# A histogram whose high one-hots are made half by DVE and half by POOL

## The chip, the core and the metric

The kernel runs on one core of a Trainium2 chip. The metric is the device time of one execution in microseconds. The engines are named as in the profile: PE multiplies matrices (PEld loads its weights), DVE works element by element, ACT applies functions, POOL (GpSimd) here mostly issues indirect DMAs, SP issues the other DMAs.

## The reference

A graph with 12500 nodes of 64 features and 412500 edges (`src`, `dst`, an edge type out of 50, an edge weight) goes through two layers, each on a layer norm and with its result added to `x`:

```
h = max(layernorm(x), 0)
x = x + L0(h)    # softmax over the edges of a head, one weighted sum of normalised tail rows
h = max(layernorm(x), 0)
x = x + L1(h)    # two hops: score of an edge from head, tail and relation,
                 # leaky relu, softmax by head, weighted sum of tail rows, residual, L2 norm
```

Every sum and softmax goes by the head of an edge (`src`). The kernel therefore sorts the edges by head first, and for the sort it needs a histogram: how many edges each of the 12500 heads has. The change is in that histogram alone.

## The kernel before

The 412500 edges lie as 128 partitions by 3232 columns, a column being a *tile* of 128 edges, and eight tiles a *group*; that makes 404 groups (`IN_GROUPS`). A head number is split in its low seven bits (`lo_bf`, 0 to 127) and the rest (`hi_bf`, 0 to 97, of `HEAD_TILES` = 98 blocks), both kept as bf16, one number per edge.

The program has these stages, one after the other: loading and splitting, the histogram (lines 719 to 740), prefix sums, the sort (each edge's rank, and an indirect DMA that scatters its record, lines 755 to 840 and 502 to 515), layer one with an indirect gather (line 525), and two hops of layer two with indirect gathers (line 543).

In the histogram DVE makes, for each group `grp`, two tables of one-hots. `one_hot_lo` (line 722) compares 0..127 with the low numbers of eight tiles, a 128 x 1024 table in `oh_lo[b]`; `one_hot_hi` (line 728) compares 0..97 with their high numbers, 128 x 784 in `oh_hi[b]`. Both are one `tensor_tensor` with two inputs in SBUF, the row of numbers `iota_bf` and a slice of `lo_bf` or `hi_bf`, each broadcast. PE then multiplies, tile by tile, the one by the other (line 1301), and all 3232 products add up in one PSUM bank, which holds the count of each head.

What sets the order: `hist_oh` counts the groups that DVE has made, and PE waits for it; `hist_mm` counts the groups that PE has multiplied. The tables have two buffers (`b` is the group's number modulo 2), so DVE starts on a group when PE has done the one two before it (`at_least(dve, hist_mm, grp - 1)`). The loop is `rounds(engine, IN_ROUNDS, hist_round)`: two groups in each round, the first and the last round written out and the rest in a hardware loop. POOL has nothing to do in the histogram: after its constants (lines 479 to 499) it waits for `blank_done`, and then for the first positions of the sort (`dest_ready`).

Of the kernel before, what the change touches and what calls it, by code (L numbers as in the profile page):

```python
# [28 lines left out]
ALU = mybir.AluOpType  # L29
# [3 lines left out]
P = 128  # L33
# [3 lines left out]
HEAD_TILES = -(-NODES // P)  # L37
# [3 lines left out]
GROUP = 8  # L41
PAIRS = GROUP // 2
HALF = GROUP // 2
TAB = 7
TAB_STEPS = HEAD_TILES // TAB
assert TAB * TAB_STEPS == HEAD_TILES and TAB_STEPS % 2 == 0
UNROLL = 2
DEPTH = 4
IN_GROUPS = -(-PER_PART // (GROUP * DEPTH)) * DEPTH
# [11 lines left out]
W0 = D + 2  # L61
WINDOW = HALF * W0
NEG = -1.5e38
# [4 lines left out]
def at_least(engine, sem, value):  # L68

    if isinstance(value, int) and value <= 0:  # L70
        return
    engine.wait_ge(sem, value)


def rounds(engine, count, body):

    body(0)
    with engine.Fori(1, count - 1) as i:
        body(i)
    body(count - 1)  # L80


def build(nc, x_d, src_d, dst_d, type_d, weight_d, beta_d, eps_d, rel_d, fcw_d, fcb_d, out_d):
# [12 lines left out]
    with ctx:  # L96
        def sb(name, shape, dt=F32):
            return ctx.enter_context(nc.sbuf_tensor(name, shape, dt))
# [4 lines left out]
        def sem(name):  # L103
            return ctx.enter_context(nc.semaphore(name))
# [6 lines left out]
        iota_bf = sb("iota_bf", [P, P], BF16)  # L111
# [28 lines left out]
        A_ACC = A_TJ + TILES  # L140
        A_P = A_ACC + (HEAD_TILES + HALF - 1) * W0
        A_V = A_P + HEAD_TILES * RELS
# [4 lines left out]
        def part(at, size, dt=F32):  # L147
            v = arena[:, at:at + size]
            return v if dt == F32 else v.bitcast(dt)
# [9 lines left out]
        tile_of = part(A_TJ, TILES, I32)[0:1, :]  # L159
        acc = part(A_ACC, (HEAD_TILES + HALF - 1) * W0)  # L160
        acc3 = acc[:, 0:HEAD_TILES * W0].rearrange("p (t c) -> p t c", c=W0)
# [19 lines left out]
        hi_bf = part(S_HI, IN_TILES // 2, BF16)  # L181
# [5 lines left out]
        def take(size, dt=F32):  # L187
            nonlocal at
            v = part(at, size, dt)
            at += size  # L190
            return v

        oh_lo = [take(GROUP * P // 2, BF16) for _ in range(2)]
        oh_hi = [take(GROUP * HEAD_TILES // 2, BF16) for _ in range(2)]
# [8 lines left out]
        pos_lo = take(GROUP, I32)  # L203
        pos_hi = take(GROUP, I32)
        pad8 = take(GROUP)
        dest_f = take(GROUP)
        dest8 = [take(GROUP, I32) for _ in range(DEPTH)]
        hist = take(HEAD_TILES)
# [43 lines left out]

        stg = [part(A_T + n * TAB * ROW, TAB * ROW).rearrange("p (m r) -> p m r", r=ROW) for n in range(2)]
        emb_t = [part(A_T + (2 + n) * TAB * P, TAB * P)[0:D + 1, :] for n in range(2)]
        assert A_T + 4 * TAB * P <= A_END

# [10 lines left out]
        blank_done = sem("blank_done")  # L267
        hist_oh = sem("hist_oh")
        hist_mm = sem("hist_mm")
        to_pe = sem("to_pe")  # L270
        from_pe = sem("from_pe")
        tile_i_ready = sem("tile_i_ready")
# [66 lines left out]
        IN_ROUNDS = IN_GROUPS // UNROLL  # L339
# [32 lines left out]
        def _(sp):  # L372
# [55 lines left out]
            for p in (1, 2):  # L428

                for n in range(TAB_STEPS):  # L430
                    sp.wait_ge(tab_staged[p], n + 1)
                    sp.dma_start(hop_d[n * TAB * P:(n + 1) * TAB * P, :].rearrange("(m p) r -> p m r", p=P),
                                 stg[n % 2]).then_inc(tab_out[p][n % 2], 16)
# [34 lines left out]
        def _(pool):  # L468
            g = indirect = nc.gpsimd
# [28 lines left out]
            link(g.iota(tile_no_i[:], pattern=[[1, BLOCKS]], base=0, channel_multiplier=BLOCKS))  # L498
            g.memset(fcwa[:, D:D + 1], 0.0).then_inc(const_ready, 1)


            pool.wait_ge(blank_done, 16)

# [151 lines left out]
        def _(dve):  # L655
            v = nc.vector
# [64 lines left out]
            def one_hot_lo(b, first):  # L721
                return v.tensor_tensor(oh_lo[b].rearrange("p (s c) -> p s c", s=GROUP),  # L722
                                       iota_bf[:].unsqueeze(1).to_broadcast([P, GROUP, P]),
                                       lo_bf[:, bass.ds(first, GROUP)].unsqueeze(2).to_broadcast([P, GROUP, P]),
                                       ALU.is_equal)

            def one_hot_hi(b, first):
                return v.tensor_tensor(oh_hi[b].rearrange("p (s c) -> p s c", s=GROUP),  # L728
                                       iota_bf[:, 0:HEAD_TILES].unsqueeze(1).to_broadcast([P, GROUP, HEAD_TILES]),
                                       hi_bf[:, bass.ds(first, GROUP)].unsqueeze(2).to_broadcast([P, GROUP, HEAD_TILES]),  # L730
                                       ALU.is_equal)

            def hist_round(i):
                for b in range(2):
                    grp = 2 * i + b
                    at_least(dve, hist_mm, grp - 1)
                    one_hot_lo(b, grp * GROUP)
                    one_hot_hi(b, grp * GROUP).then_inc(hist_oh, 1)
            rounds(dve, IN_ROUNDS, hist_round)
            dve.wait_ge(hist_mm, IN_GROUPS + 1)  # L740
            link(v.tensor_copy(hist, banks[6][:, 0:HEAD_TILES]))
# [234 lines left out]
            def sums(p):  # L976
# [18 lines left out]
                def add(grp, b):  # L995
                    _, tiles = nc.values_load_multi_w_load_instructions(
                        tile_of[:, bass.ds(grp * GROUP, GROUP)], engines=[mybir.EngineType.DVE], min_val=0,
                        max_val=HEAD_TILES - 1, skip_runtime_bounds_check_because="clamped when made")
                    for h in range(2):
                        dve.wait_ge(summed[p], 2 * grp + h + 1)  # L1000
                        at_least(dve, added[p], 2 * grp + h)
                        to = acc[:, bass.ds(tiles[HALF * h] * W0, WINDOW)]
                        v.tensor_tensor(to, to, banks[2 * b + h][:, 0:WINDOW], ALU.add).then_inc(added[p], 1)  # L1003
# [106 lines left out]
            def hop(p):  # L1110
# [50 lines left out]
                def add_ops(c, g):  # L1161

                    grp = CHUNK_GROUPS * (c - 1) + g
                    _, tiles = nc.values_load_multi_w_load_instructions(
                        tile_of[:, bass.ds(grp * GROUP, GROUP)], engines=[mybir.EngineType.DVE], min_val=0,
                        max_val=HEAD_TILES - 1, skip_runtime_bounds_check_because="clamped when made")
                    if g == 0:

                        at_least(dve, added[p], 2 * CHUNK_GROUPS * (c - 1))
                        to = acc[:, bass.ds(tiles[0] * W0, D + 1)]  # L1170
                        v.tensor_scalar(to, to, rescale[:], None, ALU.mult).then_inc(rescaled[p], 1)
                        dve.wait_ge(rescaled[p], c)
                    for h in range(2):
                        dve.wait_ge(summed[p], 2 * grp + h + 1)
                        at_least(dve, added[p], 2 * grp + h)
                        to = acc[:, bass.ds(tiles[HALF * h] * W0, WINDOW)]
                        v.tensor_tensor(to, to, banks[2 + h][:, 0:WINDOW], ALU.add).then_inc(added[p], 1)
                        yield
# [57 lines left out]
            for p in (1, 2):  # L1236
# [4 lines left out]
                for n in range(TAB_STEPS):  # L1241
                    b = n % 2
                    dve.wait_ge(tab_mm[p], n + 1)
                    for m, count in ((0, 4), (4, TAB - 4)):
# [3 lines left out]
                        ins = v.tensor_copy(p_tab[:, first_rel:first_rel + count * RELS].rearrange("p (m c) -> p m c", m=count),  # L1248
                                            both[:, :, RELS:2 * RELS])
# [19 lines left out]
        def _(pe):  # L1269
# [27 lines left out]
            def hist_round(i):  # L1297
                for b in range(2):
                    pe.wait_ge(hist_oh, 2 * i + b + 1)
                    for s in range(GROUP):  # L1300
                        ins = t.matmul(count, oh_lo[b][:, s * P:(s + 1) * P],
                                       oh_hi[b][:, s * HEAD_TILES:(s + 1) * HEAD_TILES],
                                       start=False, stop=False, skip_group_check=True)
                    ins.then_inc(hist_mm, 1)
            rounds(pe, IN_ROUNDS, hist_round)
            t.matmul(count, zeros_bf[:], zeros_bf[:, 0:HEAD_TILES], start=False, stop=True,
                     skip_group_check=True).then_inc(hist_mm, 1)
# [80 lines left out]
            def add_window(window, tiles, h, one_hot, right, width):  # L1388

                first = tiles[HALF * h]  # L1390
                t.matmul(window[:, 0:WINDOW], zeros_bf[:], zeros_wide[:, 0:WINDOW], start=True, stop=False,  # L1391
# [23 lines left out]
            for p in (1, 2):  # L1415
                pe.wait_ge(tab_ready[p], 1)

                for n in range(TAB_STEPS):
                    b = n % 2
                    pe.wait_ge(tab_emb[p], n + 1)  # L1420
                    at_least(pe, tab_copied[p], n - 1)
                    for m in range(TAB):
                        ins = t.transpose(banks[2 * b + m // 4][:, (m % 4) * P:(m % 4 + 1) * P], stg[b][:, m, :],
                                          identity[:])
# [3 lines left out]
                    for m in range(TAB):  # L1428
                        ins = t.matmul(banks[4 + 2 * b + m // 4][:, (m % 4) * 2 * RELS:(m % 4 + 1) * 2 * RELS],  # L1429
                                       emb_t[b][:, m * P:(m + 1) * P], ab[:], start=True, stop=True)  # L1430
# [108 lines left out]
```

## Time and profile before

| | us |
|---|---|
| median of 3 runs (19379.93 to 19393.37) | 19388.02 |
| span of the profiled execution, first to last instruction | 19368.7 |
| what lies between this span and the median | 19.3 |
| histogram, DVE's first to PE's last instruction (334 to 1151) | 817 |
| sort, POOL's first scatter to its last (1180 to 5325) | 4145 |

The profiled execution is told by its span alone; its own time as the runs are timed, launch and end included, is not on the page. The page gives, in this order, the busy share of each engine, the same in 40 equal slices of the span (a digit is a tenth of a slice, so the histogram is most of the second and third slice), the chain of work that ended last, and groups of equal instructions. Rows of a timeline read: start and duration in us, engine, line, operation, output and inputs, and in brackets how long the engine stood idle before, and for whom.

### The profile page before, as it was taken

The page shows a single profiled execution, that of the slowest core. Times are in us where ns is not written, and L with a number is a line of the kernel's source. Part 1 is how long each engine was busy: PE and PEld are TensorE (multiplying, and loading weights), DVE is VectorE, ACT ScalarE, POOL GpSimd, SP SyncE. Part 2 cuts the span into 40 slices and gives each one's busy share as a digit, 9 for nine tenths or more (in the row PEclk, how much of TensorE's full clock was granted, in tenths as well). Part 3 has the DMA queues.
Part 4 walks back from the last instruction along what each step waited for, and adds up shares of the span by engine and source line. Part 5 has one row for each costly group of instructions (what it writes and reads, how often), then busy time and mean ns, then how long its engine had stood idle before and what let it go on. Part 6 is the DMA issues. An engine that isn't in the chain of part 4 may idle for free.

```text
span 19368.7 us, 258341 instructions
## 1 busy us (share of the span) xinstructions
PE 11680.4 (60%) x63013; PEld 11009.6 (57%) x63014; DVE 9954.5 (51%) x29402; ACT 3376.3 (17%) x12184; POOL 13057.3 (67%) x13237
## 2 busy tenths in 40 slices
PE   1456777666613333333326777778774777777775
PEld 0346666555513333333326777777774777777775
DVE  4986666666652222222234555555553555555554
ACT  0011111111111111111111111121111211111111
POOL 0047777777727777777746777777773777777774
PEclk9986555666655555555555555555555555555555
DMA  0000000000011111111133333333343333333334
GB/s 28 0 1 2 2 2 2 2 2 2 2 42 25 25 25 25 25 25 25 25 44 90 103 103 101 103 102 102 103 100 67 102 102 103 103 103 102 103 103 83
DMA packets 1513278, 1068.07 MB, mean 55 GB/s; under 512 B 1205931, under 2 KB 1243563, under 8 KB 1511467
## 3 DMA queue, kind: packets, MB, share of 16 engines
q0 software_dynamic: 422912, 552.71, 13.2%
q1 hardware_dynamic: 1089580, 505.15, 9.9%
q8 instruction: 460, 7.54, 0.2%
q14 instruction: 326, 2.67, 0.0%
HBM read 799.49 MB, written 257.43 MB: 55 GB/s over the span
## 4 chain that ended last, share of the span: by engine, by line
POOL 51%; issue 30%; DVE 8%; DMA 5%; PE 3%; another core or an unknown queue 1%; DVEq 1%; POOLq 1%; ACT 0%; SPq 0%
POOL arena L543 33%; POOL arena L525 16%; DMA sorted_records<-arena 4%; DVE arena L722 3%; POOL sorted_records L509 2%; PE bank L1395 1%; PE bank L1350 1%; DVE arena L784 1%; PE bank L1429 0%; DMA arena<-hop_table,idx_c 0%; DVE arena L816 0%; PE bank L1321 0%; DVE arena L813 0%; DVE arena L807 0%
## 5 line engine op out<-in xcount | busy, mean ns | idle before, releaser
L543 POOL DMA_INDIRECT arena<-hop_table,idx_c x6656 | 6588.7, 990 | 2578.2 <-issue 2027.5
L509 POOL DMA_INDIRECT sorted_records<-arena x3232 | 3160.9, 978 | 2157.9 <-DVE arena L816 1296.2
L1395 PEld LDWEIGHTS bank<-arena 128*128 128x128 f32 x19968 | 4535.7, 332 | 0.1
L1395 PE MATMUL bank<-arena 128*128 128x65 f32 (+1 forms) x19968 | 4514.1, 406 | 0.0
L525 POOL DMA_INDIRECT arena<-xn_table,idx x3328 | 3303.5, 993 | 1353.3 <-issue 1013.9
L1456 PE MATMUL bank<-arena 128*128 x13312 | 2998.3, 416 | 302.1 <-DVE arena L1126 302.1
L1456 PEld LDWEIGHTS bank<-arena 128*128 128x128 f32 x13312 | 2933.3, 333 | 336.5 <-issue 336.5
L1391 PE MATMUL bank<-zeros_wide,zeros_bf 128*128 128x264 bf16 x2496 | 1032.3, 414 | 3320.4 <-issue 2762.2
L645 ACT ACTIVATE arena<-arena 128x64 f32<-128x64 f32 x6656 | 1679.4, 335 | 5899.9 <-DVE arena L1137 5851.2
L1391 PEld LDWEIGHTS bank<-zeros_wide,zeros_bf 128*128 128x128 bf16 x2496 | 462.3, 185 | 3460.4 <-issue 2874.7
L1003 DVE TENSOR_TENSOR arena<-arena,bank 128x264 f32 x832 | 357.4, 430 | 3336.7 <-PE bank L1395 3336.7
L1350 PE MATMUL bank<-arena 128*128 128x98 f32 x6464 | 1706.9, 413 | 430.7 <-DVE arena L792 430.7
L1350 PEld LDWEIGHTS bank<-arena 128*128 128x128 f32 x6464 | 1420.3, 304 | 516.9 <-DVE arena L792 510.1
L1149 DVE TENSOR_TENSOR arena<-bank,arena 128x400 f32<-128x400 f32 x832 | 475.8, 572 | 2063.7 <-DMA arena<-hop_table,idx_c 2062.8
L1126 DVE TENSOR_SCALAR arena<-bank,iota_col 128x1024 f32<-128x1024 bf16 x832 | 1067.4, 1283 | 857.7 <-PE bank L1439 845.1
L607 ACT ACTIVATE arena<-arena 128x64 f32<-128x64 f32 x3328 | 839.2, 334 | 3509.5 <-DMA arena<-xn_table,idx 3502.6
L784 DVE SCALAR_TENSOR_TENSOR arena<-bank,arena,earlier 128x128 f32<-128x128 f32 (+1 forms) x3232 | 1123.1, 416 | 3.7 <-PE bank L1321 3.7
L722 DVE TENSOR_TENSOR arena<-iota_bf,arena 128x1024 bf16<-128x1024 bf16 x808 | 1060.8, 1313 | 14.8 <-DMA sorted_records<-arena 14.8
L1137 DVE TENSOR_TENSOR arena<-iota_row,hl_s 128x1024 f32<-128x1024 f32 x832 | 1015.1, 1220 | 0.0
L1439 PE MATMUL bank<-identity_bf,hl_c 128*128 128x128 bf16 x6656 | 877.9, 313 | 162.5 <-issue 135.5
L1439 PEld LDWEIGHTS bank<-identity_bf,hl_c 128*128 128x128 bf16 x6656 | 822.0, 165 | 171.1 <-issue 168.5
L728 DVE TENSOR_TENSOR arena<-iota_bf,arena 128x784 bf16<-128x784 bf16 x808 | 856.9, 1061 | 0.0
(260 smaller groups left out, 10795.4 us busy)
## 6 DMA issues: line engine op xcount, KB each, us to landing
gathered_rows<-arena SPq DMA_DIRECT2D x832, 256.0 KB
arena<-gathered_rows SPq DMA_DIRECT2D x832, 256.0 KB
arena<-hop_table,idx_c POOLq DMA_INDIRECT x6656
arena<-xn_table,idx POOLq DMA_INDIRECT x3328, 2.4
sorted_records<-arena POOLq DMA_INDIRECT x3232, 2.1
hop_table<-arena SPq DMA_DIRECT2D x28, 448.0 KB, 3.0
sorted_records<-arena SPq DMA_DIRECT2D x1, 6656.0 KB, 17.1
arena<-sorted_records SPq DMA_DIRECT2D x1, 6656.0 KB, 18.4
```

What stands on the lines that cost most here:

```text
L509: g.indirect_dma_start(out=sorted_d, out_offset=bass.IndirectOffsetOnAxis(ap=dest8[k][:, s:s + 1], axis=0), in_=rec8[k][:, 4 * s:4 * s + 4 ...
L525: g.indirect_dma_start(out=rows[k][:, s * D:(s + 1) * D], out_offset=None, in_=xn_d, in_offset=bass.IndirectOffsetOnAxis(ap=idx8[k][:, s:s ...
L543: indirect.indirect_dma_start(out=rows[k][:, s * ROW:(s + 1) * ROW], out_offset=None, in_=hop_d, in_offset=bass.IndirectOffsetOnAxis(ap=id ...
L645: ins = a.activation(rhs[b][:, s * W0:s * W0 + D], back[k][:, s * D:(s + 1) * D], ACT.Copy, scale=rhs[b][:, s * W0 + D:s * W0 + D + 1])
L722: return v.tensor_tensor(oh_lo[b].rearrange("p (s c) -> p s c", s=GROUP), iota_bf[:].unsqueeze(1).to_broadcast([P, GROUP, P]), lo_bf[:, ba ...
L784: ins = v.scalar_tensor_tensor(junk[s][:, 0:width], banks[1 + h][:, (s % 4 + 1) * P - width:(s % 4 + 1) * P], rec8[k][:, 4 * s:4 * s + 1], ...
L1126: v.tensor_scalar(oh_t[b], banks[4 + b][:].bitcast(BF16), iota_col[:], None, ALU.is_equal).then_inc(oht_ready[p], 1)
L1350: ins = t.matmul(banks[4 + h][:, (s % 4) * HEAD_TILES:(s % 4 + 1) * HEAD_TILES], lo_t[b][:, s * P:(s + 1) * P], counts[q % 2], start=True, ...
L1391: t.matmul(window[:, 0:WINDOW], zeros_bf[:], zeros_wide[:, 0:WINDOW], start=True, stop=False, skip_group_check=True)
L1395: ins = t.matmul(in_window(window, tiles[s], first, n, width), one_hot[:, s * P:(s + 1) * P], right[:, s * W0:s * W0 + width], start=False ...
L1439: ins = t.transpose(banks[4 + g % 2][:].bitcast(BF16)[:, s * P:(s + 1) * P], hl_c[:, g * GROUP + s:g * GROUP + s + 1].to_broadcast([P, P]) ...
L1456: ins = t.matmul(banks[b][:, s * RELS:(s + 1) * RELS], oh_t[b][:, s * P:(s + 1) * P], p_tab[:, bass.ds(tiles[s] * RELS, RELS)], start=True ...
```

## The change

DVE now makes the high one-hots of the first four tiles of each group only (`SHARE`), as one `tensor_tensor` of 128 x 392. POOL makes those of the other four, one `tensor_scalar` of 128 x 98 each, which compares the row 0..97 with one number per partition. [...] PE waits for both makers (`hist_oh` and `hist_oh_pool`). POOL, like DVE, waits for `hist_mm` of two groups before, and counts `hist_begun` between two waits.

```diff
--- before.py
+++ after.py
@@ -41,6 +41,7 @@
 GROUP = 8
 PAIRS = GROUP // 2
 HALF = GROUP // 2
+SHARE = 4
 TAB = 7
 TAB_STEPS = HEAD_TILES // TAB
 assert TAB * TAB_STEPS == HEAD_TILES and TAB_STEPS % 2 == 0
@@ -203,6 +204,7 @@
         pos_lo = take(GROUP, I32)
         pos_hi = take(GROUP, I32)
         pad8 = take(GROUP)
+        hi8 = [take(GROUP) for _ in range(2)]
         dest_f = take(GROUP)
         dest8 = [take(GROUP, I32) for _ in range(DEPTH)]
         hist = take(HEAD_TILES)
@@ -267,6 +269,10 @@
         blank_done = sem("blank_done")
         hist_oh = sem("hist_oh")
         hist_mm = sem("hist_mm")
+        hist_oh_pool = sem("hist_oh_pool")
+        cols_ready = sem("cols_ready")
+        hist_begun = sem("hist_begun")
+        pool_cols = sem("pool_cols")
         to_pe = sem("to_pe")
         from_pe = sem("from_pe")
         tile_i_ready = sem("tile_i_ready")
@@ -499,6 +505,28 @@
             g.memset(fcwa[:, D:D + 1], 0.0).then_inc(const_ready, 1)
 
 
+            pool.wait_ge(cols_ready, 1)
+
+            def pool_columns(grp, b):
+                g.tensor_copy(hi8[b], hi_bf[:, bass.ds(grp * GROUP, GROUP)]).then_inc(pool_cols, 1)
+
+            def hist_round(i):
+                for b in range(2):
+                    grp = 2 * i + b
+                    at_least(pool, hist_mm, grp - 1)
+                    pool.sem_inc(hist_begun, 1)
+                    pool.wait_ge(pool_cols, grp + 1)
+                    pool.sem_inc(hist_begun, 1)
+                    for s in range(SHARE, GROUP):
+                        ins = g.tensor_scalar(oh_hi[b][:, s * HEAD_TILES:(s + 1) * HEAD_TILES], iota_bf[:, 0:HEAD_TILES],
+                                              hi8[b][:, s:s + 1], None, ALU.is_equal)
+                        if s == GROUP - 2 and not (isinstance(grp, int) and grp == IN_GROUPS - 1):
+                            at_least(pool, hist_oh_pool, grp)
+                            pool_columns(grp + 1, 1 - b)
+                    ins.then_inc(hist_oh_pool, 1)
+            pool_columns(0, 0)
+            rounds(pool, IN_ROUNDS, hist_round)
+
             pool.wait_ge(blank_done, 16)
 
             def scatter_round(i):
@@ -735,7 +763,11 @@
                     grp = 2 * i + b
                     at_least(dve, hist_mm, grp - 1)
                     one_hot_lo(b, grp * GROUP)
-                    one_hot_hi(b, grp * GROUP).then_inc(hist_oh, 1)
+                    v.tensor_tensor(oh_hi[b][:, 0:SHARE * HEAD_TILES].rearrange("p (s c) -> p s c", s=SHARE),
+                                    iota_bf[:, 0:HEAD_TILES].unsqueeze(1).to_broadcast([P, SHARE, HEAD_TILES]),
+                                    hi_bf[:, bass.ds(grp * GROUP, SHARE)].unsqueeze(2).to_broadcast([P, SHARE, HEAD_TILES]),
+                                    ALU.is_equal).then_inc(hist_oh, 1)
+            dve.sem_inc(cols_ready, 1)
             rounds(dve, IN_ROUNDS, hist_round)
             dve.wait_ge(hist_mm, IN_GROUPS + 1)
             link(v.tensor_copy(hist, banks[6][:, 0:HEAD_TILES]))
@@ -1297,6 +1329,7 @@
             def hist_round(i):
                 for b in range(2):
                     pe.wait_ge(hist_oh, 2 * i + b + 1)
+                    pe.wait_ge(hist_oh_pool, 2 * i + b + 1)
                     for s in range(GROUP):
                         ins = t.matmul(count, oh_lo[b][:, s * P:(s + 1) * P],
                                        oh_hi[b][:, s * HEAD_TILES:(s + 1) * HEAD_TILES],
```

The three engines' loops, as they stand in the program. First DVE before, the start of the hardware loop of the histogram (`ISA` and `REGISTER_ALU` rows are the queue's own register work for the waits and addresses):

```order
L78 UNCONDITIONAL_BRANCH
L78 ISA
L722 ISA [waits hist_mm]
L722 TENSOR_TENSOR arena<-iota_bf,arena 128x1024
L728 ISA
L728 TENSOR_TENSOR arena<-iota_bf,arena 128x784
```

and DVE now, the same place:

```order
L79 UNCONDITIONAL_BRANCH
L79 ISA
L750 ISA [waits hist_mm]
L750 TENSOR_TENSOR arena<-iota_bf,arena 128x1024
L766 ISA
L766 TENSOR_TENSOR arena<-iota_bf,arena 128x392
```

The second table of a group is half as wide; the number of DVE's instructions and its wait are the same. Next POOL before, from the last constants to the first scatters of the sort:

```order
L497 IOTA iota_col_i 128x1 [waits pool_step]
L498 IOTA tile_no_i 128x26 [waits pool_step]
L499 MEMSET fcwa 64x1 [waits pool_step]
L509 DMA sorted_records<-arena 425984x4 [waits blank_done,dest_ready]
L509 DMA sorted_records<-arena 425984x4 x7
```

and POOL now, the hardware loop that stands between these two, its first group and the wait of its second:

```order
L79 UNCONDITIONAL_BRANCH
L79 ISA
L518 REGISTER_ALU [waits hist_mm]
L521 TENSOR_SCALAR arena<-iota_bf,arena 128x98 [waits pool_cols]
L521 TENSOR_SCALAR arena<-iota_bf,arena 128x98 x2
L511 ISA [waits hist_oh_pool]
L511 COPY arena<-arena 128x8
L521 TENSOR_SCALAR arena<-iota_bf,arena 128x98
L518 REGISTER_ALU [waits hist_mm]
```

POOL has five instructions in each group that read SBUF, four compares and a copy, ahead of the sort's scatters in its queue. Last PE before, the hardware loop of the histogram's products:

```order
L78 ISA
L1301 MATMUL bank<-arena 128x98 [waits hist_oh]
L1301 MATMUL bank<-arena 128x98 x7
L1299 REGISTER_ALU
L1301 MATMUL bank<-arena 128x98 [waits hist_oh]
```

and PE now:

```order
L79 ISA
L1334 MATMUL bank<-arena 128x98 [waits hist_oh_pool,hist_oh]
L1334 MATMUL bank<-arena 128x98 x7
L1331 REGISTER_ALU
L1334 MATMUL bank<-arena 128x98 [waits hist_oh_pool,hist_oh]
```

The first product of each group waits for a second engine now; the products are the same.

## Rows read from the trace of the kernel before

**Rows 1.** The page: the span, and its 40 slices for DVE and POOL.

```profile
span 19368.7 us, 258341 instructions
...
DVE  4986666666652222222234555555553555555554
...
POOL 0047777777727777777746777777773777777774
```

**Rows 2.** Busy time by stretch: the histogram, then the sort.

```profile
core 0: us, PE busy (x) PEld busy (x) DVE busy (x) ACT busy (x) POOL busy (x), PEclk, DMA share, GB/s
334.00:1151.00 817.00, 337.27 (x3233) 251.37 (x3233) 816.07 (x808) 0.00 (x0) 0.00 (x0) 1.00 0.00 0
1164.00:5271.00 4107.00, 2780.44 (x16065) 2479.77 (x16065) 2828.33 (x16439) 756.05 (x2009) 3119.47 (x3191) 0.61 0.03 2
```

**Rows 3.** PE's group of the histogram: busy, mean ns, idle before it.

```profile
L1301 PE MATMUL bank<-arena 128*128 128x98 bf16 x3232 | 337.2, 281 | 495.1 <-DVE arena L728 495.1
```

**Rows 4.** Timeline of the histogram: start, duration in us, engine, line.

```profile
701.20 1.39 DVE L722 TENSOR_TENSOR arena<-iota_bf,arena 128x1024 bf16<-128x1024 bf16 x1
...
701.50 0.83 PE L1301 MATMUL bank<-arena 128*128 128x98 bf16 x8 [1.19 <-DVE arena L728]
702.33 1.14 DVE L728 TENSOR_TENSOR arena<-iota_bf,arena 128x784 bf16<-128x784 bf16 x1
703.22 1.39 DVE L722 TENSOR_TENSOR arena<-iota_bf,arena 128x1024 bf16<-128x1024 bf16 x1
...
709.28 1.39 DVE L722 TENSOR_TENSOR arena<-iota_bf,arena 128x1024 bf16<-128x1024 bf16 x1
```

**Rows 5.** By line, DVE's one-hots over both stages: min/median/max ns.

```profile
L722 DVE TENSOR_TENSOR arena<-iota_bf,arena x808: 1218/1227/1579, 333.6 to 5284.6; 128x1024 bf16<-128x1024 bf16 x162
L722 DVEq FUSED_REGOPS  x796: 57/69/100, 336.6 to 5241.4; - x199
...
L728 DVE TENSOR_TENSOR arena<-iota_bf,arena x808: 967/972/1329, 334.7 to 5285.8; 128x784 bf16<-128x784 bf16 x162
```

**Rows 6.** Timeline of POOL at the program's start, DVE still idle.

```profile
3.01 0.31 POOL L487 MEMSET earlier<- 128x256 f32 x1
3.40 0.29 POOL L488 TENSOR_SCALAR_AFFINE_SELECT earlier<-earlier 128x128 f32<-128x128 f32 x1
3.75 0.20 POOL L490 MEMSET lower_of<- 128x128 f32 x1
```

**Rows 7.** Timelines of POOL and DVE in the first gather.

```profile
6003.48 0.94 POOL L525 DMA_INDIRECT arena<-xn_table,idx  x1 [0.30 <-issue]
6004.73 1.84 POOL L525 DMA_INDIRECT arena<-xn_table,idx  x1 [0.30 <-issue]
...
6004.53 1.23 DVE L990 TENSOR_TENSOR arena<-iota_row,arena 128x1024 f32<-128x1024 f32 x1
```

**Rows 8.** Timelines of POOL and DVE early in the sort.

```profile
1182.80 0.97 POOL L509 DMA_INDIRECT sorted_records<-arena  x1 [0.30 <-issue]
1184.08 1.68 POOL L509 DMA_INDIRECT sorted_records<-arena  x1 [0.30 <-issue]
...
1183.35 0.43 DVE L763 COPY arena<-arena 128x32 f32<-128x32 f32 x1
...
1183.69 1.22 DVE L722 TENSOR_TENSOR arena<-iota_bf,arena 128x1024 bf16<-128x1024 bf16 x1
1184.83 0.16 DVE L813 SCALAR_TENSOR_TENSOR arena<-arena 128x8 f32<-128x8 int32 x1
1184.90 0.97 DVE L728 TENSOR_TENSOR arena<-iota_bf,arena 128x784 bf16<-128x784 bf16 x1
```

**Rows 9.** By line, POOL's scatter and DVE's record copy: min/median/max ns.

```profile
L509 POOL DMA_INDIRECT sorted_records<-arena x3232: 971/972/1991, 1180.0 to 5324.0; - x191
...
L763 DVE COPY arena<-arena x404: 176/181/432, 1164.2 to 5284.3; 128x32 f32 x132, 128x32 f32<-128x32 f32 x3
```

## The prediction

> **What bounds the kernel now.** I read the page first, then the busy time by stretch, then the timelines. On the page DVE's slices are full (9) from the second to the start of the third, and POOL's show 0 and 4 there, while later POOL's stand at 7 and DVE's at 2 to 6 [rows 1]. That early stretch is the histogram, 334 to 1151 us: DVE is busy 816.07 of 817 us, PE 337.27, POOL not at all [rows 2]. PE stands idle 495.1 us there behind the high one-hots [rows 3], so DVE sets the pace. The timeline gives that pace: a low table starts at 701.20, the high one at 702.33, the next low one at 703.22, and four groups later one starts at 709.28, so a group takes 8.08 / 4 = 2.02 us, and 404 of them 816 us [rows 4]. PE's eight products begin 0.3 us after the next low table and take 0.83 us, well inside.
>
> What follows the histogram is late by what it is late. The sort starts from its counts, and is then paced by POOL's scatters, 3232 of them from 1180.0 to 5324.0, 1.28 us each [rows 9], so a faster DVE or PE there ends nothing earlier; PE's granted clock, 1.00 (2.4 GHz) in the histogram and 0.61 in the sort, between its two levels [rows 2], matters to neither sum. A microsecond in the histogram is a microsecond of the kernel. The sum is made on the span of 19368.7 us and carried over to the median, 19388.0, which lies 19.3 above it.
>
> **What the change takes from DVE.** The low table has 1024 elements and a median of 1227 ns, the high one 784 and 972 ns [rows 5]: 255 ns for 240 elements, 1.06 ns each. 392 elements fewer are 0.417 us, so DVE alone would need 2.02 - 0.42 = 1.60 us a group. Its start-to-start times give 1.13 - 0.89 = 0.24 us for the same 240 elements [rows 4], nearly the same. If nothing else counted, 404 x 0.417 = 168 us would go. PE would still be hidden: 0.83 us of products and some tenths of waiting are less than 1.60.
>
> **What it adds on POOL.** Five instructions a group that read SBUF and write it: four compares of 98 elements and a copy of 8. The trace has no compare of POOL. Nearest is the AFFINE_SELECT of 128 elements, one input, one output: 0.29 us [rows 6]. The compare has 30 elements fewer and one more operand, the number per partition; I take 0.29 for each of the five, 1.46 us a group. From below: a MEMSET, which reads nothing, takes 0.31 us for 256 elements and 0.20 for 128, 0.86 ns an element, so 0.20 - 30 x 0.00086 = 0.17 us for 98, 0.87 us a group. From above: chained instructions start 0.35 us apart (3.40 to 3.75), 1.75 us a group, and two pieces of queue work of 0.07 us as on DVE [rows 5] make it 1.89.
>
> Since POOL has no other work in this stretch, 1.46 us beside DVE's 1.60 would cost nothing. The question is whether the two can run beside each other, and there the trace speaks, though not with a compare. In the first gather POOL's indirect DMA takes 0.94 us, but the one that starts at 6004.73 takes 1.84 [rows 7]. It began while DVE's L990 ran, a `tensor_tensor` with both inputs in SBUF, started at 6004.53. The 0.90 us too much end at 6005.63, 1.10 us after DVE's start, where its 1024 elements have been read (1024 x 1.06 ns = 1.09 us). The DMA in front of it, begun at 6003.48 and still running at 6004.40, is not longer, so it is the start of a POOL instruction, where it reads its indices, that DVE holds up. In the sort the very instruction that fills the histogram, L722, does it: the scatter begun at 1184.08 takes 1.68 us instead of 0.97; the 0.71 us end at 1184.79, again 1.10 us after L722's start at 1183.69 [rows 8, 9]. POOL gets its turn there before DVE's next table, L728 at 1184.90. And DVE can stand behind POOL: its copy L763, 181 ns in the median, took 0.43 us at 1183.35 and ended at 1183.78, when the scatter begun at 1182.80 was through (0.97 us) [rows 8, 9].
>
> In the histogram DVE runs nothing but such two-input tables, without a gap. So each of POOL's five starts meets one, and waits. POOL gets in between two tables, that is twice in a group; it falls behind, DVE runs to the end of its two buffers and waits for PE, and only then do POOL's other three run without hindrance. In these terms a group costs DVE's time and POOL's one after the other: 1.60 + 5 x 0.29 = 3.06 us, 1.04 more than 2.02. PE's products (0.83 us) fall beside POOL's next group. 404 x 1.04 = 420 us: 19388 + 420 = 19808 us.
>
> The ends of this case: with 0.17 us an instruction 1.60 + 0.87 = 2.47, +182, 19570; with 1.89 us on POOL 3.49, +594, 19982; and if each of four changes of hands in a group costs the 0.04 us that lie between the two engines' turns in the sort (1184.79 to 1184.83), 3.65, +658, 20046.
>
> Whether DVE's tables wait for a running compare as POOL waits for them is not in a row; I take it that they do, as DVE's copy does. The Trainium skill (SBUF — State Buffer, Who interferes with whom) says that a DVE instruction with two SBUF inputs and a GpSimd instruction that reads SBUF exclude each other, and that the one that comes first keeps the port pair for all of its duration; by that rule the sum is one after the other to the full, +420 us; the rows show no more of it than POOL's side and the copy's.
>
> The 0.29 us is a duration on POOL, and its rows start further apart. The Trainium skill (Perfetto Trace Analysis, GPSIMD Engine Instruction) says that spans on GpSimd are unreliable and that spacing should be used; by it the sum would take 0.35 us five times, 1.60 + 1.75 = 3.35, or +537 us, 19925. That spacing holds a wait on a semaphore that the compares don't have, so I keep 0.29 and the 0.35 for the upper end.
>
> PE's new wait holds back the eight products queued behind it, and DVE and POOL wait for these two groups later; that chain is in the sum, since POOL's turn and PE's 0.83 us fall beside each other. POOL's own waits hold back the sort's scatters, which start from the finished counts anyway. DVE's one increment ahead of the loop and POOL's first copy, once each, cost nothing that can be seen.
>
> **The rivals.**
> - Only POOL is held up, DVE never. Then DVE needs 1.60 us a group, two of POOL's five fit between its tables, three run while DVE waits: 1.60 + 3 x 0.29 = 2.47, +182 us, 19570; with 0.17 each 1.60 + 0.51 = 2.11, +36, 19424. For it: L722, begun at 1183.69 with the scatter of 1182.80 still running, took its usual 1.22 us [rows 5, 8]; but a scatter reads at its start, not to its end. Against: DVE's copy waits.
> - Faster: a compare holds the port so briefly, or its reading runs so far ahead, that the tables hide it. Then DVE paces at 1.60 and POOL's 1.46 + 0.14 fits just within: -168, 19220. It decides for a gain as long as POOL's share, waits included, stays under 2.02. Against it are the 0.90 and 0.71 us of rows 7 and 8.
> - POOL is the bound by itself, without any waiting: it needs over (2.02 - 0.14) / 5 = 0.38 us an instruction, a third above the row. At 0.45 us it would be 2.39 a group, +149, 19537.
> - Something between: 1.94 to 2.10 us a group, no difference.
>
> **How the numbers follow.** One after the other 0.73; only POOL held up 0.12; POOL by itself 0.03; between 0.04; faster 0.08. Within 0.2%, 39 us, is what a measurement of this kernel hardly tells from no change, 0.10 us a group. So slower 0.88, same 0.04, faster 0.08. The time is that of the likeliest, 19808, whose own range is 19570 to 20046. The range that holds 8 in 10 goes down to the low end of the first rival, 19424, and up to 20060, a little above the dearest case.
>
> **What will show it.** Right: the histogram lasts some 1240 us instead of 817; PE's idle time before its products is released by POOL; DVE is idle behind PE about as long as POOL's three free compares take; POOL's first compares of a group, or DVE's tables beside them, are longer than those that run alone. Half right: DVE's tables keep 1.23 and 0.56 us, and only POOL's rows are stretched. Wrong: the low tables start 1.6 us apart, POOL's five rows take 0.3 us each beside them, and all that follows begins 168 us earlier. The sort, the gather and the hops should keep their lengths.

## The result, and the profile after

The changed kernel takes 19889.7 us in the median (19885.6 to 19898.6), the kernel before 19389.0 in the same comparison: a ratio of 1.0259, 95% interval 1.0244 to 1.0273, so 501 us slower. The forecast was 19808, within 19424 to 20060.

The page of the changed kernel, against [rows 1]: the span, and the slices of DVE and POOL.

```profile
span 19885.9 us, 262974 instructions
...
DVE  2556666666664222222223555555554555555554
...
POOL 3997777777754777777773777777773777777774
```

A slice is 484 us before (497 now), so the histogram, 334 to 1151, was the end of the first slice, all of the second and the first 183 us of the third. POOL's second and third slice are full now, and DVE's, which were at 9 and 8, both stand at 5. The histogram has changed its bound. The lines of POOL's scatters and of the histogram's products (min/median/max ns, first and last start) say where the time lies:

```profile
L537 POOL DMA_INDIRECT sorted_records<-arena x3232: 971/973/1950, 1685.7 to 5828.5; - x191
...
L1334 PE MATMUL bank<-arena x3232: 240/282/285, 338.3 to 1656.6; 128*128 128x98 bf16 x191
```

The sort starts at 1685.7 instead of 1180.0 [rows 9], 505.7 us later, and lasts 4143 us as before (4144). Nearly the whole loss is in front of it: the two spans differ by 517.2 us. That is more than the 501 between the medians, as the profiled execution of the kernel before was a quick one: the 19.3 us that the prediction carries from the span to the median are 3.8 in the changed kernel (19889.7 - 19885.9), and no fixed part of the time. The products now run from 338.3 to 1656.6, 1318 us for 404 groups, 3.27 us each where it was 2.02 [rows 4].

The groups of this stretch by line (busy us, mean ns of one, idle time before and what ended it), against [rows 3] for PE:

```profile
L521 POOL TENSOR_SCALAR arena<-iota_bf,arena 128x98 bf16<-128x98 bf16 x1616 | 953.5, 605 | 0.2 <-POOL arena L511 0.2
L750 DVE TENSOR_TENSOR arena<-iota_bf,arena 128x1024 bf16<-128x1024 bf16 x404 | 516.5, 1278 | 626.2 <-PE bank L1334 611.3 <-DMA sorted_records<-arena 14.9
L511 POOL CAST arena<-arena 128x8 f32 x400 | 395.8, 990 | 0.0
L1334 PE MATMUL bank<-arena 128*128 128x98 bf16 x3232 | 328.1, 278 | 1010.5 <-POOL arena L521 1010.5
...
L766 DVE TENSOR_TENSOR arena<-iota_bf,arena 128x392 bf16<-128x392 bf16 x404 | 223.4, 553 | 0.0
```

PE waits for POOL's compares (L521), 1010.5 us, and DVE for PE, 611.3. POOL's copy of a group's eight high numbers from bf16 to f32 (`pool_columns`, L511, made one group ahead) takes 0.99 us, and its compares 0.61 on average. The timeline of one group shows that these are not prices (start, duration, engine, line; the brackets give idle time):

```profile
902.19 1.29 DVE L750 TENSOR_TENSOR arena<-iota_bf,arena 128x1024 bf16<-128x1024 bf16 x1 [1.51 <-PE bank L1334]
902.53 0.99 POOL L511 CAST arena<-arena 128x8 f32 x1
903.40 0.55 DVE L766 TENSOR_TENSOR arena<-iota_bf,arena 128x392 bf16<-128x392 bf16 x1
903.50 0.84 POOL L521 TENSOR_SCALAR arena<-iota_bf,arena 128x98 bf16<-128x98 bf16 x1
904.33 1.03 POOL L521 TENSOR_SCALAR arena<-iota_bf,arena 128x98 bf16<-128x98 bf16 x2
904.49 0.81 PE L1334 MATMUL bank<-arena 128*128 128x98 bf16 x8 [2.46 <-POOL arena L521]
905.33 0.53 POOL L521 TENSOR_SCALAR arena<-iota_bf,arena 128x98 bf16<-128x98 bf16 x1
905.48 1.27 DVE L750 TENSOR_TENSOR arena<-iota_bf,arena 128x1024 bf16<-128x1024 bf16 x1 [1.53 <-PE bank L1334]
905.81 0.99 POOL L511 CAST arena<-arena 128x8 f32 x1
```

POOL is never idle. The copy and a group's last compare run beside DVE's two tables and are long, 0.99 and 0.84 us; the three compares that start while DVE waits start 0.50 us apart. From copy to copy it is 905.81 - 902.53 = 3.28 us.

### The profile page after: what moved, and what is told of

It reads as the page before. It is cut to its first block, busy times and chain, and to the rows that moved or that the text cites. A ratio compares the mean times of both kernels' runs of the same rounds, so it can differ in the third digit from the quotient of the medians.

```text
span 19885.9 us, 262974 instructions
## 1 busy us (share of the span) xinstructions
PE 11701.5 (59%) x63013; PEld 11033.5 (55%) x63014; DVE 9841.0 (49%) x29402; ACT 3376.3 (17%) x12184; POOL 14389.6 (72%) x15257
## 4 chain that ended last, share of the span: by engine, by line
POOL 50%; issue 28%; DMA 5%; DVE 4%; PE 2%; DVEq 1%; POOLq 1%; ACT 0%; SPq 0%
POOL arena L571 32%; POOL arena L553 16%; DMA sorted_records<-arena 4%; POOL sorted_records L537 2%; PE bank L1428 1%; PE bank L1462 0%; DMA arena<-hop_table,idx_c 0%; DVE arena L848 0%; PE bank L1383 0%; DVE arena L845 0%; DVE arena L816 0%; DVE arena L839 0%; POOLq L537 0%; DVE arena L841 0%; PE bank L1456 0%
## 5 line engine op out<-in xcount | busy, mean ns | idle before, releaser
L1489 PEld LDWEIGHTS bank<-arena 128*128 128x128 f32 x13312 | 2933.3, 333 | 336.5 <-issue 336.5
L1158 DVE TENSOR_SCALAR arena<-bank,iota_col 128x1024 f32<-128x1024 bf16 x832 | 1066.7, 1282 | 787.3 <-PE bank L1472 784.9
L750 DVE TENSOR_TENSOR arena<-iota_bf,arena 128x1024 bf16<-128x1024 bf16 x808 | 1011.3, 1252 | 626.2 <-PE bank L1334 611.3
L521 POOL TENSOR_SCALAR arena<-iota_bf,arena 128x98 bf16<-128x98 bf16 x1616 | 953.5, 605 | 0.2 <-POOL arena L511 0.2
L1334 PE MATMUL bank<-arena 128*128 128x98 bf16 x3232 | 328.1, 278 | 1010.5 <-POOL arena L521 1010.5
```

The costliest lines, as they stand in the source:

```text
L1158: v.tensor_scalar(oh_t[b], banks[4 + b][:].bitcast(BF16), iota_col[:], None, ALU.is_equal).then_inc(oht_ready[p], 1)
L1489: ins = t.matmul(banks[b][:, s * RELS:(s + 1) * RELS], oh_t[b][:, s * P:(s + 1) * P], p_tab[:, bass.ds(tiles[s] * RELS, RELS)], start=True ...
```

## The experiments

Theory L: a POOL instruction that reads SBUF waits while DVE reads a table with two SBUF inputs. Theory O: the durations are POOL's own. Theory R: the round trip POOL, PE, DVE over two buffers. The times of experiments 3, 4, 7 and 8 are those of one execution each, so they carry no interval.

**1. The control: no second SBUF input on DVE, no POOL.** In the histogram of the kernel before, the row 0..127 is read from PSUM:

```diff
+            iota_ps = banks[5][:, 0:P]
+            link(v.tensor_copy(iota_ps, iota_row[:]))
...
-                    one_hot_lo(b, grp * GROUP)
...
+                    v.tensor_tensor(oh_lo[b].rearrange("p (s c) -> p s c", s=GROUP),
+                                    iota_ps.unsqueeze(1).to_broadcast([P, GROUP, P]),
```

The high table is made in the same way, from `iota_ps[:, 0:HEAD_TILES]`.

> The kernel before, but the row 0..127 that DVE compares with lies in a PSUM bank in the histogram, so that each table has one input in SBUF instead of two; POOL has nothing to do there. It is the control for the next run. All theories: DVE paces at 2.02 us a group as before if the PSUM input costs nothing, 19389 us; if it adds up to 0.06 us to each of the 808 tables, up to +48 us.

Measured: 19387.4 us, ratio 0.9995 (0.9986 to 1.0005). A table from PSUM takes 1.21 us where it took 1.22; the input costs nothing, and the next runs can use it.

**2. The changed kernel with the row in PSUM.** The same two edits on the changed kernel.

> The changed kernel with the same row in PSUM, so that DVE's tables have one input in SBUF. Theory L (a POOL instruction that reads SBUF waits until DVE's table with two SBUF inputs has been read): the waits go; POOL then needs four compares of 0.50 us and a copy of 0.1 to 0.2, 2.1 to 2.2 us a group instead of 3.27, and is the bound by itself, since DVE needs 1.60: 19430 to 19470 us. Theory O (0.99 us for the copy and 0.60 on average for the compares are what these cost on POOL, whatever DVE does): 3.27 us a group as in the changed kernel, 19890 us. Theory R (the round trip POOL, PE, DVE over two buffers sets the pace): nearly as O, 19850 to 19890 us, with idle time on POOL.

Measured: 19445.5 us, ratio 1.0026 (1.0016 to 1.0036), 444 us less than the changed kernel. The groups of its histogram by line:

```profile
L521 POOL TENSOR_SCALAR arena<-iota_bf,arena 128x98 bf16<-128x98 bf16 x1616 | 816.7, 516 | 0.2 <-POOL arena L511 0.2
L768 DVE TENSOR_TENSOR arena<-bank,arena 128x1024 bf16<-128x1024 f32 x404 | 494.6, 1224 | 179.3 <-PE bank L1340 179.2
...
L511 POOL CAST arena<-arena 128x8 f32 x400 | 71.7, 179 | 0.0
```

Its products start from 336.5 to 1200.1, 2.14 us a group. The copy fell from 0.99 to 0.18 us. Theory L stands, O falls with the copy, and so does R: the round trip is the same, and 1.13 us a group are gone. The row in PSUM is f32 where `iota_bf` was bf16, but the type does not make the wait: the table beside which a gather waited in [rows 7] has two f32 inputs. The rest, 0.12 us a group over the 2.02 of before, is POOL's own pace: four compares, 0.50 us from start to start, and 0.17 for the copy are 2.17.

**3 and 4. Who holds up whom, and with what.** DVE makes all tables from SBUF as before, PE waits for DVE alone, and POOL's five instructions write to spare memory; only the end of the histogram waits for them. In the second run they are memsets.

```diff
-                        ins = g.tensor_scalar(oh_hi[b][:, s * HEAD_TILES:(s + 1) * HEAD_TILES], iota_bf[:, 0:HEAD_TILES],
+                        ins = g.tensor_scalar(spare[b][:, s * HEAD_TILES:(s + 1) * HEAD_TILES], iota_bf[:, 0:HEAD_TILES],
...
-                    pe.wait_ge(hist_oh_pool, 2 * i + b + 1)
```

> DVE makes all tables with two SBUF inputs as in the kernel before and PE waits for DVE alone; POOL's four compares and its copy run beside it into spare memory, and only the end of the histogram waits for them. Theory L, POOL alone held up: DVE's tables keep starting 1.14 and 0.89 us apart, 2.02 us a group, for 817 us; POOL gets two turns in a group meanwhile, two fifths of its work, and does the other 240 groups behind DVE at 2.2 us: 19389 + 530 = about 19920 us. Lock on both sides: DVE's tables are late by POOL's reads too, 2.4 to 3.0 us a group. Theory O: POOL 3.27 us a group all the time, histogram 1321 us, 19890 us, and no change of POOL's durations when DVE is through.

> As the run before, but POOL's five instructions a group are memsets of the same sizes, which write SBUF and read nothing. Theory L: reads alone are held up, a memset takes 0.1 to 0.2 us beside DVE's tables, POOL keeps DVE's pace of 2.02 us: 19389 us. If any POOL instruction that touches SBUF is held up: memsets of 0.4 us and more, POOL behind DVE, 19500 to 19900 us.

Measured: 20083 us with the reads, 19380 with the memsets. Timeline with the reads:

```profile
899.09 1.28 DVE L751 TENSOR_TENSOR arena<-iota_bf,arena 128x1024 bf16<-128x1024 bf16 x1
899.46 2.11 POOL L522 TENSOR_SCALAR arena<-iota_bf,arena 128x98 bf16<-128x98 bf16 x1
900.29 0.96 DVE L757 TENSOR_TENSOR arena<-iota_bf,arena 128x784 bf16<-128x784 bf16 x1
901.18 1.28 DVE L751 TENSOR_TENSOR arena<-iota_bf,arena 128x1024 bf16<-128x1024 bf16 x1
901.52 0.99 POOL L512 CAST arena<-arena 128x8 f32 x1
902.38 0.96 DVE L757 TENSOR_TENSOR arena<-iota_bf,arena 128x784 bf16<-128x784 bf16 x1
902.49 2.30 POOL L522 TENSOR_SCALAR arena<-iota_bf,arena 128x98 bf16<-128x98 bf16 x1
```

and the groups of the run with memsets up to 1151 us:

```profile
L751 DVE TENSOR_TENSOR arena<-iota_bf,arena 128x1024 bf16<-128x1024 bf16 x404 | 490.0, 1213 | 14.9 <-DMA sorted_records<-arena 14.9
...
L522 POOL MEMSET arena<- 128x98 bf16 x1614 | 228.9, 180 | 584.8 <-PE bank L1332 584.7
```

DVE's groups stand 901.18 - 899.09 = 2.09 us apart, 0.07 more than alone: DVE is hardly held up by POOL. POOL is held up by DVE, and more than expected: a compare takes 2.1 to 2.3 us, two tables, where theory L had one. So POOL got less done beside DVE, 437 instructions or 87 groups up to 1151 us where 160 were expected, and the run is 160 us over the 19920 expected. Memsets are not held up at all: 0.18 us each, and the run takes the time of the kernel before. It is the reading.

**5. Without the copy on POOL.** ACT makes it; POOL keeps four compares, DVE its two SBUF inputs. The question is now whether a compare waits once or twice.

```diff
-                g.tensor_copy(hi8[b], hi_bf[:, bass.ds(grp * GROUP, GROUP)]).then_inc(pool_cols, 1)
...
+                    a.copy(hi8[b], hi_bf[:, bass.ds(grp * GROUP, GROUP)]).then_inc(pool_cols, 1)
```

> The changed kernel with POOL's copy of the eight numbers given to ACT, which is idle in the histogram; POOL has the four compares alone, DVE's tables have two SBUF inputs as in the changed kernel. In the changed kernel the copy stands 0.8 us behind the low table, and the last compare 0.3 behind the high one. Theory W2 (a compare reads twice, its number per partition and then its row, and stands behind a table each time, as the 2.1 us of a compare beside full tables suggest): the last compare now meets the low table with its number and the high one with its row, ends as late as before, and the round of POOL, PE and DVE stays at 3.1 to 3.3 us a group: 19830 to 19900 us. Theory W1 (each instruction stands once, then runs on beside DVE): the last compare ends with the high table, some 2.9 us a group, 19740 us. If waiting were a price of the copy alone: 2.3 us a group, 19500 us.

Measured: 19844.0 us, ratio 1.0237 (1.0219 to 1.0254). Taking 0.99 us of copy off a POOL that is never idle gave back 46 us, 0.11 us a group. The timeline:

```profile
899.96 1.28 DVE L751 TENSOR_TENSOR arena<-iota_bf,arena 128x1024 bf16<-128x1024 bf16 x1 [1.43 <-PE bank L1335]
900.34 1.70 POOL L518 TENSOR_SCALAR arena<-iota_bf,arena 128x98 bf16<-128x98 bf16 x1
901.17 0.55 DVE L767 TENSOR_TENSOR arena<-iota_bf,arena 128x392 bf16<-128x392 bf16 x1
```

The last compare, begun under the low table, ends at 902.04, and that is 0.45 us after the high table has been read (901.17 + 392 x 1.06 ns = 901.59): it stood behind both. The wait moved from the copy to the compare. PE's products wait for that compare and DVE's next low table for PE, so the round stays nearly as long. The time is the one that W2 expected, a wait for each of two reads; W1 had 19740.

**6. Three tiles on POOL, the row in PSUM.** `SHARE = 5` in experiment 2.

> The changed kernel with the compared row in PSUM (one SBUF input for each of DVE's tables) and three of eight tiles on POOL instead of four. By the durations of the run with four tiles POOL needs 3 x 0.503 + 0.17 = 1.68 us a group, DVE 2.02 - 3 x 0.104 = 1.71. If the wait for DVE's reads was all that stood between the two engines: 1.71 to 1.76 us a group, 0.26 to 0.31 less than before, 19265 to 19285 us. If queue work or the round trip over two buffers adds: 1.9 us, 19340 us.

Measured: 19255.2 us, ratio 0.9930 (0.9914 to 0.9947): 136 us faster than before, and 10 us under the expected range. Groups of its histogram:

```profile
L521 POOL TENSOR_SCALAR arena<-iota_bf,arena 128x98 bf16<-128x98 bf16 x1212 | 629.8, 528 | 13.8 <-POOL arena L511 0.2
L768 DVE TENSOR_TENSOR arena<-bank,arena 128x1024 bf16<-128x1024 f32 x404 | 488.9, 1210 | 0.1
L1340 PE MATMUL bank<-arena 128*128 128x98 bf16 x3232 | 336.9, 281 | 368.8 <-DVE arena L772 347.8 <-POOL arena L521 21.0
```

DVE has no idle time (0.1 us) and sets the pace, 1.71 us a group. The idea of the change works once the two engines don't read through the same place and the share fits.

**7 and 8. POOL's prices, without and with the wait.** As experiment 3, but POOL's instructions differ (s is the tile), and DVE's row lies in PSUM in the first and in SBUF in the second.

```diff
+                        if s == 5:
+                            ins = g.tensor_scalar(sp, iota_bf[:, 0:HEAD_TILES], 3.0, None, ALU.is_equal)
+                        elif s == 6:
+                            ins = g.tensor_copy(sp, iota_bf[:, 0:HEAD_TILES])
```

> Nobody waits for POOL but the end of the histogram; DVE makes all tables with the row in PSUM, so nothing stands in POOL's way. POOL's five instructions a group go into spare memory and differ: two compares with a number per partition, one compare with a constant, one copy of 98 elements, one copy of 8. It prices POOL's instructions. If the number per partition makes the compare dear: 0.50 us with it, 0.2 to 0.35 with the constant. If comparing itself does: 0.50 for both, 0.2 to 0.35 for the copy. If it is the elements in bf16: 0.4 to 0.5 for all but the copy of 8.

> The same five instructions beside DVE's tables with two SBUF inputs, without a gap between tables. Theory W2: a compare with a number per partition takes some 2.1 us (two tables), the compare with a constant and the copies some 1.0 us (one table each). Theory W1: all of them about 1.0 to 1.2 us. A lock on both sides would make DVE's tables start 1.4 us and more apart; POOL alone held up leaves 1.14 to 1.21 and 0.89 to 0.95.

Measured: 19394.7 and 19906.1 us. Groups by line without the wait (row in PSUM), where L528 compares with a number per partition, L524 with a constant, L526 copies 98 elements, L512 eight:

```profile
L528 POOL TENSOR_SCALAR arena<-iota_bf,arena 128x98 bf16<-128x98 bf16 x808 | 427.0, 529 | 84.8 <-issue 84.3 <-POOL arena L512 0.2
L524 POOL TENSOR_SCALAR arena<-iota_bf 128x98 bf16<-128x98 bf16 x404 | 182.8, 453 | 0.0
L526 POOL COPY arena<-iota_bf 128x98 bf16<-128x98 bf16 x404 | 107.7, 267 | 0.0
L512 POOL CAST arena<-arena 128x8 f32 x400 | 76.8, 192 | 0.0
```

and with it (row in SBUF), up to 1151 us:

```profile
L528 POOL TENSOR_SCALAR arena<-iota_bf,arena 128x98 bf16<-128x98 bf16 x223 | 489.5, 2204 | 0.2 <-POOL arena L512 0.2
...
L524 POOL TENSOR_SCALAR arena<-iota_bf 128x98 bf16<-128x98 bf16 x112 | 123.3, 1101 | 0.0
L512 POOL CAST arena<-arena 128x8 f32 x109 | 114.8, 1054 | 0.0
L526 POOL COPY arena<-iota_bf 128x98 bf16<-128x98 bf16 x111 | 104.0, 937 | 0.0
```

A compare is dear, 0.45 us against 0.27 for a copy of the same size (other arithmetic was not run); the number per partition adds 0.08. The expectation that either the number or the comparing alone makes the price was too simple. And the number per partition costs a second wait: 2.20 us with it, 1.10 with a constant, 0.94 to 1.05 for copies. That fits two reads, each behind a table of its own. DVE starts 391 low tables in the 817 us of the second run, 2.09 us a group as in experiment 3, so the lock on both sides, 1.4 us and more from table to table, is out.

**9 and 10. The same cure where POOL sets the pace.** [Rows 7] showed the wait in the kernel before: POOL's indirect DMAs stand behind DVE's tables. Here the tables of the gather and of both hops get their row from a free part of PSUM bank 7; the second run adds experiment 6.

```diff
+            iota_pg = banks[7][:, 3 * P:4 * P]
...
-                                    iota_row[:].unsqueeze(1).to_broadcast([P, GROUP, P]),
+                                    iota_pg.unsqueeze(1).to_broadcast([P, GROUP, P]),
...
+            link(v.tensor_copy(iota_pg, iota_row[:]))
```

> The kernel before, its histogram untouched (no work for POOL in it), but in the gather of layer one and in both hops the row 0..127 that DVE compares with lies in PSUM, so that the tables of one-hots there have one input in SBUF. If a POOL instruction that reads SBUF stands behind DVE's two-input tables wherever they meet, then POOL's indirect DMAs, which pace these stages, lose their long ones: the gather's mean of 993 ns goes to the median of 944, 0.049 x 3328 = 163 us, the hops' 990 likewise, 0.046 x 6656 = 306 us, of which a part is due to DVE's product of two SBUF tables and stays: 18920 to 19080 us. If the long DMAs have another reason, no change, 19390 us.

> The run before and the histogram with three of eight tiles on POOL and the row in PSUM together. The two lie in different stages, so the gains add: 130 us less than the run before, 18790 to 18950 us. If the stages disturbed each other, less than that.

Measured: 18975.3 us, ratio 0.9794 (0.9777 to 0.9810), and 18841.0 us, ratio 0.9724 (0.9708 to 0.9740). The lines of the gathers in the first (min/median/max ns):

```profile
L525 POOL DMA_INDIRECT arena<-xn_table,idx x3328: 941/947/984, 5671.5 to 9832.8; - x196
...
L543 POOL DMA_INDIRECT arena<-hop_table,idx_c x6656: 941/947/1296, 10106.6 to 18754.7; - x196
```

No gather of layer one takes over 0.98 us any more, where one took 1.84 [rows 7]; in the hops the longest takes 1.30. There DVE's product of two SBUF tables (L1158) was left as it is, and the longest gather begins under one:

```profile
18622.25 0.56 DVE L1158 TENSOR_TENSOR arena<-arena 128x400 f32<-128x400 f32 x1
...
18622.33 1.30 POOL L543 DMA_INDIRECT arena<-hop_table,idx_c  x1 [0.30 <-issue]
```

Of the 170 gathers of the hops over 0.99 us in this trace, 131 begin while that product runs; a run without it was not made. The two gains add: 400 us, and 134 more.

## Why the prediction was right or wrong

- *DVE alone would need 1.60 us a group*: right. The half table takes 0.553 us; in experiment 6, with five tiles, DVE paces at 1.71.
- *POOL's starts stand behind DVE's two-input tables* ([rows 7, 8]): right, and shown by experiments 2 and 4. It is 444 of the 501 us. Not every row given for it holds: the DMA of 6003.48 in [rows 7] ended at 6004.42, before L990 began at 6004.53, so that it is not longer says nothing. The scatter of 1182.80 in [rows 8], which ran until 1183.77 and so beside L722 from 1183.69 on, took its usual 0.97 us and does say it: what is held up is the start of a POOL instruction.
- *0.29 us for each of POOL's five instructions, 1.46 a group*: wrong. The compares cost 0.50, the copy 0.17, together 2.17. The nearest row was the AFFINE_SELECT, but a compare with a number per partition is dearer though it has fewer elements, and the upper end of 0.35 an instruction was too low as well. The condition of the third rival, over 0.38 on average, was met: (4 x 0.50 + 0.17) / 5 = 0.43. POOL would have been the bound without any wait, for 0.12 us a group, about 50 us, as experiment 2 shows.
- *One after the other; DVE's tables wait for POOL's reads as DVE's copy does*: wrong. This was the step chosen without a row of its own kind: the copy has one input in SBUF, a table two. A group's tables are late by 0.07 us beside a compare (experiment 3), not by its 0.50. The Trainium skill (SBUF — State Buffer, Who interferes with whom) has the one that comes first keep the port pair for its whole duration; here that holds for DVE against POOL, not for POOL's compare against DVE, and the measurement decides.
- The two errors pulled against each other. One after the other with the right prices would be 1.60 + 2.17 = 3.77 us. What was measured, 3.27, is POOL's 2.17 and 1.12 of waiting: the copy 0.81 behind the low table (0.99 - 0.18), the last compare 0.31 behind the high one (0.84 - 0.53). Over 404 groups the 1.12 are 452 us and the 0.12 to 0.15 of POOL's own pace 50 to 60, together what was lost. The forecast of 3.06 was near for a partly wrong reason: the mechanism is that of the first rival, *only POOL is held up*, which with compares at 0.50 gives 1.60 + 3 x 0.50 = 3.10. The 0.17 still missing lie with DVE, whose two tables take 903.95 - 902.19 = 1.76 us in the timeline from the first one's start to the second one's end.
- *What will show it*: PE released by POOL, right; the histogram of some 1240 us, 1318 measured; sort unchanged, right. DVE idle behind PE about as long as POOL's three free compares take: right in length, 611.3 / 404 = 1.51 us and 3 x 0.50, but made up otherwise. In the timeline DVE's half table ends at 903.95, POOL's last compare at 904.34, PE's products run from 904.49 to 905.30, and DVE starts at 905.48; the three free compares run beside that. The mark that the prediction named for its half-right case, tables that keep their length and POOL's rows that are stretched, is what the trace shows, but for 0.05 us of the low table (1.28 and 0.55 us, where it named 1.23 and 0.56).

What stays open: that a compare waits twice because it reads its number and its row one after the other is an inference from 2.20 against 1.10 us; the trace has no row for a single read. The 0.07 us by which a group of tables is late are there only where both engines read SBUF in this way: beside memsets (experiment 4) DVE's low tables start 901.29 - 899.27 = 2.02 us apart, and with the row in PSUM beside POOL's reads (experiment 7) 901.37 - 899.36 = 2.01. Why it is 0.07, and not the compare's whole length, stays open.

## What to carry to other kernels

Before moving work to POOL, look for POOL instructions in the trace that start under a DVE instruction with two SBUF inputs and are longer than their median: the excess is a wait that the new work will have too, and here a compare with a number per partition had it twice. Put one of DVE's inputs in PSUM, if it is small and constant, before splitting the work; here that cost DVE nothing and was worth more (400 us in the gathers) than the split itself (136 us). And price an instruction that the trace does not hold by an experiment: the nearest row was off by 70%.

## What the runs showed of the hardware

- POOL, comparing 98 bf16 numbers with one per partition, starts 0.50 us apart, with a constant 0.40 (901.19 to 901.59 us in the trace of experiment 7), a copy of them 0.21, a memset in experiment 4 has 0.18 us of duration.
- An indirect DMA issued by POOL stands behind DVE's read as well: 0.94 us became 1.84 [rows 7], and without the second SBUF input none of 3328 was over 0.984 us.
- A DVE table from a PSUM and an SBUF input takes 1.21 us, from two SBUF inputs 1.22.
